# Urgent work first in a step, half of the squares on ScalarE, and one ring of ten rooms

### What is the reference?

```python
xn = layernorm(x)                                  # x: 16 x 512 x 256
qg, kv = split_heads(xn @ Wqg, 16), split_heads(xn @ Wkv, 16)
q, g = qg[..., :16], qg[..., 16:]                  # keys of 16, values of 64
k, v = kv[..., :16], kv[..., 16:]
q, k, v = l2norm(q), l2norm(k), l2norm(v)
attn = square(relu(einsum('bhid,bhjd->bhij', q, k)))
out = tanh_norm(einsum('bhij,bhjd->bhid', attn, v)) * tanh(silu(g))
attention = out.reshape(b, n, 16 * 64) @ Wout
# experts: route each token to 4 of 16 by sigmoid scores, in 2 of 4 groups
h = silu(xn @ gate_w[e].T) * (xn @ up_w[e].T)
routed = sum(weight[t, e] * (h @ down_w[e].T) for the four e of token t)
shared = mlp(xn, sh_gate_w, sh_up_w, sh_down_w)
x + attention + routed + shared
```

### Which lines change?

Five edits. Within a step, VectorE, ScalarE and GpSimd take their pieces by a rank (`RANK`): rectifying first, then `take` and `sqh`, then the pieces that empty a bank or hand half-precision parts on, then the rest, and squares last. ScalarE gets every odd square outside the tile stretch and every fourth square in it. `ring` is gone: `relu` writes into `pf`, which has ten rooms, the square is written over it, and it is `relu` that waits, for the values of five steps before. `add` takes two blocks of tokens at a time and alternates between them. For the last batch gates, `WB`, `gated` and `O` are placed closer together, and two `WB` stand ahead of the first `O`. Up to that batch's gates TensorE's order is the same, and SyncE's is the same throughout.

```diff
 def by_act(n):
...
-    return n % every == every - 1
+    return n % 8 in ((1, 3, 5, 7) if every == 4 else (3, 7))
...
 def place_after(b):
...
+    last = b == B - 1
     for t in range(NP_):
-        g = base + (4 + 2 * t if t < 3 else 3 * t + 1)
+        g = base + (2 + t // 2 if last else 4 + 2 * t if t < 3 else 3 * t + 1)
         at("pe", g, "G", b, t)
         at("act", g, "gate", b, t)
     for t in range(NP_):
-        w = base + 8 + 3 * t
+        w = h + 8 + (t if last else 3 * t)
         at("pe", w, "WB", b, t)
         at("dve", w, "gated", b, t)
         at("act", w + 1, "ah", b, t)
         at("pool", w + 1, "al", b, t)
-        at("pe", w + 3, "O", b, t)
+        at("pe", w + (2 if last else 3), "O", b, t)
...
+RANK = {"relu": 0, "square": 5, "take": 2, "sqh": 2}
+RANK.update({kind: 3 for kind in ("raw", "turned", "silu", "gate", "wt", "ya", "xf", "logits", "hn", "hid", "gated", "yd",
+                                  "loqk", "hl", "al")})
...
-        out += [(step, key) for key in PLACED[engine].get(step, [])]
+        keys = PLACED[engine].get(step, [])
+        if engine in ("act", "dve", "pool"):
+            keys = sorted(keys, key=lambda key: RANK.get(key[0], 4))
+        out += [(step, key) for key in keys]
...
             def square(n):
                 dve.wait_ge(relu_done, n + 1)
-                if n // 2 >= LAG + 1:
-                    dve.wait_ge(av_step, n // 2 - LAG)
-                tt(pf[:, n % NH_, :], ring[:, n % NR_, :], ring[:, n % NR_, :], ALU.mult).then_inc(pf_dve, 1)
+                tt(pf[:, n % NH_, :], pf[:, n % NH_, :], pf[:, n % NH_, :], ALU.mult).then_inc(pf_dve, 1)
...
-                link = Chain(add_step, TOPK * n)
-                m = NB * c + k
+                done = TOPK * n
                 for j in range(TOPK):
-                    link(v.scalar_tensor_tensor(out=z, in0=yg[n % 4][:, j, :],
-                                                scalar=w_tok[:, TOPK * m + j:TOPK * m + j + 1], in1=z,
-                                                op0=ALU.mult, op1=ALU.add))
+                    for m in range(2):
+                        if j:
+                            dve.wait_ge(add_step, done - 1)
+                        w = TOPK * (NB * c + k + m) + j
+                        v.scalar_tensor_tensor(out=z[:, k + m, :], in0=yg[(n + m) % 4][:, j, :], scalar=w_tok[:, w:w + 1],
+                                               in1=z[:, k + m, :], op0=ALU.mult, op1=ALU.add).then_inc(add_step, 1)
+                        done += 1
...
             def relu(n):
                 act.wait_ge(sim_full, n + 1)
-                if n >= NR_:
-                    act.wait_ge(*squared(n - NR_))
-                a(ring[:, n % NR_, :], sim[n % 2][:, :], ACT.Relu, scale=S_SCALE).then_inc(relu_done, 1)
+                if n >= NH_:
+                    act.wait_ge(av_step, (n - NH_) // 2 + 1)
+                a(pf[:, n % NH_, :], sim[n % 2][:, :], ACT.Relu, scale=S_SCALE).then_inc(relu_done, 1)
...
-                    pool.wait_ge(add_step, TOPK * (m - 3))
+                    pool.wait_ge(add_step, 2 * TOPK * ((m - 4) // 2 + 1))
```

More of the change, by code:

```diff
@@ L55 @@
 LAG = 2
-NH_ = 2 * (LAG + 1)
-NR_ = 4
+NH_ = 10
 NW = 3
@@ L120, in place_attention @@
         g = base + s
-        if TAKE_FIRST and s % NB == 2 and g > 2:
-            at("act", g, "take", (g - 6) // STEPS, (g - 6) % STEPS // NB)
         for n in (2 * g, 2 * g + 1):
@@ L125, in place_attention @@
             at("act" if by_act(n) else "dve", g, "square", n)
[L126 to L129, removed]
+    for t in range(NP_):
+        at("act", base + NB * t + NB - 1 + LAG, "take", b, t)
 def place_heads(b):
@@ L134, in place_heads @@
     for t in range(NP_):
-        at("act", base + 4 * t + 6, "sqh", b, t)
-        at("pe", base + 4 * t + 7, "N", b, t)
-        at("dve", base + 4 * t + 7, "hn", b, t)
+        s = base + NB * t + NB + LAG
+        at("act", s, "sqh", b, t)
+        at("pe", s + 1, "N", b, t)
+        at("dve", s + 1, "hn", b, t)
 def place_unit(key, gate_step, up_step, down_step):
@@ L160, in place_after @@
     at("sp", base + 1, "xtg", b)
[L161 to L167, removed]
+    h = base + LAG - 2
+    at("dve", h + 4, "heads", b, 0)
+    at("dve", h + 4, "heads", b, 1)
+    at("dve", h + 5, "heads", b, 2)
+    at("act", h + 5, "th", b)
+    at("dve", h + 6, "heads", b, 3)
+    at("pe", h + 7, "WT", b)
+    at("act", h + 7, "wt", b)
+    last = b == B - 1
     for t in range(NP_):
-        g = base + (4 + 2 * t if t < 3 else 3 * t + 1)
+        g = base + (2 + t // 2 if last else 4 + 2 * t if t < 3 else 3 * t + 1)
         at("pe", g, "G", b, t)
@@ L177, in place_after @@
         at("pool", w + 1, "al", b, t)
-        at("pe", w + 3, "O", b, t)
+        at("pe", w + (2 if last else 3), "O", b, t)
     place_unit(("s", b, 0), base + 5, base + 6, base + 10)
-    place_unit(("s", b, 1), base + 11, base + 12, base + 16)
+    if last:
+        place_unit(("s", b, 1), base + 6, base + 7, base + 11)
+    else:
+        place_unit(("s", b, 1), base + 11, base + 12, base + 16)
     at("sp", base + 20 if b < B - 1 else base + 3, "res", b)
-    at("dve", base + 33, "fin", b)
-    at("sp", base + 34, "base", b)
+    at("dve", h + (20 if last else 33), "fin", b)
+    at("sp", h + (20 if last else 34), "base", b)
 def place_prep(c):
@@ L257, in place_sums @@
             at("pool", s - 3 + 3 * k // 2, "gather", c, k)
-            at("dve", s + 3 * k // 2, "add", c, k)
-TAKE_FIRST = False
+            if k % 2:
+                at("dve", s + 3 * k // 2, "add", c, k - 1)
 for _b in range(B):
@@ L539, in gate_room @@
                 return gate_sb[:, (NP_ * b + t) % 3, :]
-            return pf[:, t, :] if t < NH_ else ring[:, t - NH_, :]
+            return pf[:, t, :]
         def slot(b, t):
@@ L874, in finish @@
                 dve.wait_ge(res_loaded, 16 * (b + 1))
+                if b in SUM_FIRST:
+                    dve.wait_ge(add_step, NB * TOPK * (SUM_NO[b] + 1))
                 for m in range(2):
@@ L882, in add @@
                 n = NB * SUM_NO[c] + k
-                dve.wait_ge(gathered[n % 4], 64 * (n // 4 + 1))
+                for m in range(2):
+                    dve.wait_ge(gathered[(n + m) % 4], 64 * ((n + m) // 4 + 1))
                 if c in SUM_FIRST:
                     dve.wait_ge(res_loaded, 16 * (c + 1))
-                    z = y_sb[:, k, :]
+                    z = y_sb
                 else:
                     dve.wait_ge(z_loaded[LATE_NO[c] % 2], 16 * (LATE_NO[c] // 2 + 1))
-                    z = zs[LATE_NO[c] % 2][:, k, :]
-                link = Chain(add_step, TOPK * n)
-                m = NB * c + k
+                    z = zs[LATE_NO[c] % 2]
+                done = TOPK * n
                 for j in range(TOPK):
-                    link(v.scalar_tensor_tensor(out=z, in0=yg[n % 4][:, j, :],
-                                                scalar=w_tok[:, TOPK * m + j:TOPK * m + j + 1], in1=z,
-                                                op0=ALU.mult, op1=ALU.add))
+                    for m in range(2):
+                        if j:
[4 more added lines that the diff above has]
+                        done += 1
             def route(g):
@@ L1251, in relu @@
                 act.wait_ge(sim_full, n + 1)
[L1252 to L1254 removed]
+                if n >= NH_:
+                    act.wait_ge(av_step, (n - NH_) // 2 + 1)
+                a(pf[:, n % NH_, :], sim[n % 2][:, :], ACT.Relu, scale=S_SCALE).then_inc(relu_done, 1)
             def square(n):
                 act.wait_ge(relu_done, n + 1)
[L1258 to L1260 removed]
+                a(pf[:, n % NH_, :], pf[:, n % NH_, :], ACT.Square).then_inc(pf_act, 1)
             def silu(*key):
```

1 line of the change is left out of this document (removed).

### What did one profiled run look like?

One profiled execution on the slowest core, in us unless ns is written; L12 is line 12 of the kernel. 1 busy time (PEld: TensorE's weight loads), 2 busy tenths in 40 slices (PEclk: granted clock), 3 DMA queues, 4 the chain that ended last, 5 costly groups with the idle time before them and its releaser, 6 DMA issues.

```text
span 2571.4 us, 39885 instructions
## 1 busy us (share of the span) xinstructions
PE 2213.8 (86%) x12217; PEld 1047.4 (41%) x12217; DVE 1978.8 (77%) x4013; ACT 1622.2 (63%) x2874; POOL 1043.5 (41%) x908
## 2 busy tenths in 40 slices
PE   4777687678889999999999999999999888888985
PEld 3333243234334444444444444444444433333432
DVE  6998999999986776657676566676657998998853
ACT  4545555566666667666666666676766665666752
POOL 1145466566832222122222122222123677775452
PEclk8767887798899999999999999999999988898997
DMA  3435455333453453544445343443443354452130
GB/s 111 121 122 165 121 162 174 105 115 108 135 184 85 105 124 95 124 101 122 101 105 121 99 117 98 106 115 105 111 114 95 90 150 117 117 138 78 58 77 22
DMA packets 377905, 290.34 MB, mean 113 GB/s; under 512 B 246464, under 2 KB 341312, under 8 KB 377440
## 3 DMA queue, kind: packets, MB, share of 16 engines
q1 hardware_dynamic: 353120, 220.65, 32.8%
q0 software_dynamic: 24576, 67.14, 8.3%
HBM read 115.75 MB, written 113.77 MB: 89 GB/s over the span
## 4 chain that ended last, share of the span: by engine, by line
PE 44%; DVE 34%; issue 12%; POOL 4%; ACT 3%; DMA 2%; DVEq 0%; ACTq 0%; POOLq 0%; SPq 0%
PE wk L1504 23%; PE av L1596 11%; DVE pf L818 8%; PE acc L1643 4%; PE sim L1583 3%; DVE zs L893 3%; PE wk L1605 2%; DVE vf L804 2%; POOL yg L1447 2%; DVE nm_t L728 2%; ACT ring L1254 2%; DVE nm_a L780 1%; DVE gate_sb L865 1%; POOL x_rows L1433 1%; DVE qkt L811 1%
## 5 line engine op out<-in xcount | busy, mean ns | idle before, releaser
L818 DVE TENSOR_TENSOR pf<-ring 128x512 f32<-128x512 f32 x834 | 629.0, 786 | 344.8 <-ACT ring L1254 336.4
L1254 ACT ACTIVATE ring<-sim 128x512 f32<-128x512 f32 x1024 | 554.3, 594 | 398.0 <-PE sim L1583 385.7
L1596 PE MATMUL av<-pf,vf 128*64 128x512 f32 x2048 | 603.6, 670 | 10.1 <-DVE pf L818 9.6
L1422 POOL TENSOR_TENSOR al<-agg,ah 128x512 f16<-128x512 f32 x128 | 160.7, 1255 | 678.5 <-ACT ah L1329 678.0
L1415 POOL TENSOR_TENSOR hl<-hf,hh 128x512 f16<-128x512 f32 x111 | 138.3, 1246 | 468.6 <-ACT hh L1275 468.5
L1447 POOL DMA_INDIRECT yg<-y_rows,at_y x256 | 267.0, 1043 | 87.0 <-issue 68.2
L1433 POOL DMA_INDIRECT x_rows<-xs,idx x256 | 266.5, 1041 | 84.0 <-issue 67.2
L1583 PE MATMUL sim<-qkt 64*128 64x512 f16 x1024 | 222.8, 407 | 40.2 <-ACT ring L1254 35.9
L1504 PE MATMUL wk<-xg,wt_t 128*128 128x512 f16 x948 | 239.4, 390 | 10.5 <-DVE qkt L811 10.5
L1583 PEld LDWEIGHTS sim<-qkt 64*128 64x128 f16 x1024 | 52.8, 93 | 455.3 <-issue 337.7
L1504 PE MATMUL wk<-wa_h,xtp 128*128 128x512 f16 (+1 forms) x1024 | 223.0, 343 | 12.5 <-issue 9.9
(11 more groups left out here) (228 smaller groups left out, 4089.9 us busy)
## 6 DMA issues: line engine op xcount, KB each, us to landing
y_rows<-yo SPq DMA_DIRECT2D x79, 512.0 KB, 3.3
wt_t<-w_parts SPq DMA_DIRECT2D x79, 384.0 KB, 3.4
raw_b<-w_exp SPq DMA_DIRECT2D x36, 384.0 KB, 3.7
x_rows<-xr SPq DMA_DIRECT2D x17, 512.0 KB, 4.8
x_sb<-x SPq DMA_DIRECT2D x16, 512.0 KB, 4.5
x_tok<-xr SPq DMA_DIRECT2D x16, 512.0 KB, 4.5
xs<-x_tok SPq DMA_DIRECT2D x64, 128.0 KB, 2.3
y_sb<-x SPq DMA_DIRECT2D x16, 512.0 KB, 5.2
```

The costliest lines, as they stand in the source:

```text
L818: tt(pf[:, n % NH_, :], ring[:, n % NR_, :], ring[:, n % NR_, :], ALU.mult).then_inc(pf_dve, 1)
L1254: a(ring[:, n % NR_, :], sim[n % 2][:, :], ACT.Relu, scale=S_SCALE).then_inc(relu_done, 1)
L1422: tt(al[:, n % 2, :], agg[:, slot(b, t), :], ah[:, n % 2, :], ALU.subtract).then_inc(a_lo, 1)
L1596: ins = mm(av[64 * half:64 * half + 64, :], vf[h % 2][:, j, hd * DV:(hd + 1) * DV], pf[:, (2 * g + half) % NH_, :], start=(j == 0), stop=( ...
```

### How long did it take before?

| | |
|---|---|
| time of 3 runs, us | 2572.99 median, 2564.82 to 3488.87 |
| profiled execution, us | 2573.24, of which its span 2571.4 |
| TensorE busy, us | 2213.8 (86%), mean granted clock 0.907 |
| VectorE busy, us | 1978.8 (77%) |
| ScalarE busy, us | 1622.2 (63%) |
| GpSimd busy, us | 1043.5 (41%) |

### What was predicted before the run?

VectorE was taken to bound stage A, TensorE stage B, VectorE with GpSimd nearly as full stage C, and round trips the last batch. 42 + 45 + 30 + 17 = 134 us off 2573.2 gave 2439 us, range 2395 to 2505 us.

### Faster or slower?

New time over old: 0.957, so faster.

The changed kernel takes 2461.65 us (median of 4 runs, 2460.66 to 2466.55) where the kernel before takes 2572.99 us (median of three runs, 2564.82 to 2578.72; a fourth, disturbed, took 3488.87 us and is left out): a ratio of 0.957 (95% interval 0.954 to 0.961), 4.3% faster. The forecast was 2439 us in a range from 2395 to 2505 us.

What follows compares the result with a forecast made beforehand.

Steps and rivals of the forecast that it cites:

- the last batch: End of the kernel: two `WB` ahead let two rounds run at a time; 17 us, bounds 8 and 25.
- stage B: 750 to 2000 us: TensorE is full; ranked pieces save 36 us of its waits and 9 us of clock, 45 us.
- Stage A: 52 to 750 us: VectorE loses 64 squares at 0.66 us each, 42 us off the stage.
- Stage C: 2000 to 2500 us: VectorE is relieved by 35 to 73 us, GpSimd comes next; 30 us, bounds 5 and 56.
- VectorE is full there: Up to 750 us: VectorE, busy 647.8 of 698 us, is the limit and TensorE waits for it.
- Rival (2): GpSimd caps stage C (10 us instead of 30), VectorE starves in stage A (20 instead of 42): 2481 us; chance 0.12.
- rival (3): Stages A and C: late squares hold `AV`, TensorE then holds VectorE; up to 160 us lost, 2599 us; chance 0.06.
- the squares are worth nothing by themselves: Stage B: the 66 squares moved to ScalarE gain nothing, since VectorE is not full; the order counts.
- Rival (1): Stage B's waits only change name, ScalarE's late `turned` and `silu` holding TensorE: 2484 us without the 45; chance 0.16.
- The room of `relu`: `relu` waits for values of five steps before, done two steps earlier in TensorE's order; costed at nothing.
- the pair of blocks: Stage C: a gather waits for two blocks; costs 2 us where GpSimd is ahead, nothing where it is behind, as here.
- rival (4): Unlinking the `add` gains nothing, so stage C gives some 22 us instead of 30: 2447 us; chance 0.08.

Runs made afterwards that it cites:

- e8: The changed kernel with the ranks only from step 128 on, the order of before ahead of that: 2459.44 us, 0.956.
- e10: e8 with three of four squares on ScalarE in stage A, 64 more: 2442.6 us, 0.949.
- e3: The changed kernel with the ranks only in steps 128 to 392, the order of before elsewhere: 2470.14 us, 0.960.
- e1: The changed kernel with the squares shared as before (every fourth, every eighth on ScalarE): 2517.95 us, 0.978.
- e5: The changed kernel with squares ranked right behind the urgent pieces, ahead of the unranked ones, instead of last: 2477.98 us, 0.963.
- e2: The kernel before with the new sharing of squares alone: 2522.06 us, 0.980.
- e7: The changed kernel with `al` of batches 11 to 14 on VectorE instead of GpSimd: 2443.56 us, 0.951.
- e6: The changed kernel with every `add` waiting for the one before it again, pairs of blocks kept: 2482.11 us, 0.964.
- e4: The changed kernel with `LAG` 3 instead of 2, which also moves `take`, `sqh`, `heads` and `WB` by a step: 2596.13 us, 1.0086.

### Why was the prediction right, and where its sum was off?

The forecast held in sign and range, and in its mechanism in stage B and the last batch. Stages A and C gave 33 us less than forecast, each for a step that was wrong; B, the last batch and the start gave 11 us more. That the sum was only 21.5 us too high is in part luck.

**Stage A, 42 us, measured 19.** This term failed, and at its first step. VectorE's busy time fell as worked out from the earlier trace rows, by 38.9 us by the windows (44 us without the rank). But "VectorE is full there" was read as "each microsecond off it is one off the stage". The 50 us in which it was not busy were spread over its 1726 instructions, 29 ns each; in the trace 18 of them are waits of over 0.12 us, and what is left is 19 ns for each. After the change the waits are 37 us. 64 squares fewer took 44 us off VectorE and 25 us off the stage (`e8`), 64 more took 35 and 13 (`e10`): 0.57, then 0.39 of what was removed. What comes next are the other engines in turn: VectorE waits for rectified scores, TensorE for scores and for pieces of VectorE. Rival (2) had this mechanism for A (20 us instead of 42); its chance was too small, its other half (10 us in C) did not come.

The other 6.3 us are rival (3): squares last do hold `AV` in stage A, 26 times and 80.6 us. Its price was read as if such a wait cost its length; removed, it was worth 6.3 us (`e3`, `e8`), since TensorE then waits for scores instead, and without the rank C1 was 5.6 us longer (`e3`), not shorter. That is far from the 134 us from which on it would have made the kernel slower.

**Stage B, 45 us, measured 51.3.** Right in mechanism and in both parts: TensorE's waits of the earlier trace rows went from 51.1 to 15.6 us, 35.5 us where 36 were forecast, and its busy time fell by 15.6 us (9 were forecast) as the clock went to 1.00: 51.1 us together. `e1` shows that it is the order with the ring and not the squares (39.1 us), `e5` that it needs the squares behind everything (20.7 us lost). No run has the new ring without the rank in B; that the rank does it is argued from the names of the waits that went, all of pieces of rank 3. The step "the squares are worth nothing by themselves" there was wrong by a little: 8.5 us in `e2`, with three rows still there:

```profile
PE wk L1504 <- DVE qkt L811: 25.0, 24, 1.3
PE wk L1504 <- DVE gate_sb L865: 13.7, 8, 1.7
PE wk L1504 <- DVE an_a L838: 8.1, 8, 1.0
```

TensorE was busy 7.5 us less there, at a clock of 0.99. On top of the order the squares gave 12.2 us. Rival (1) is one row of ScalarE, 4.8 us. The room of `relu` cost nothing in B: none of TensorE's rows there is for scores.

**Stage C, 30 us, measured 20.2.** VectorE was relieved by 61 us in C1 and 14 in C2, 75 us where 35 to 73 were forecast: the adds took 27.5 us less (26 forecast), the squares 51.5 us (35 to 47 forecast). GpSimd came next, as forecast; its share rose from 84% to 89% and VectorE got waits. The term was mis-sized: of the 56 us that GpSimd had free from 2034 to 2382 us, 30 us were to go. 21 us of them went (334 - 298.4 = 35.6 are free still), but its own work and its transfers grew by 7 us, so this stretch is 14 us shorter; 6 us came ahead of it and in C2. `e7` shows what moving `al` off GpSimd is worth, 22.6 us in C1 and C2.

The prediction also left a wait out. It costed the pair of blocks for the gathers alone, at nothing; but an `add` now waits for the second block's rows, and that is where VectorE's 30.5 us at `zs` come from. `e2`, with as many squares gone and single blocks, waits 6.6 us in C1:

```profile
DVE zs L893 <- DMA yg<-y_rows,at_y: 6.6, 6, 1.7
```

What this costs the stage stays open, since no run has unlinked adds on single blocks. C1 and C2 together take 491.4 us before, 474.4 us with the squares alone (`e2`), 471.2 us in the changed kernel, and 475.8 and 467.9 us in `e8` and `e10`, whose edits leave C as it is. So the squares alone gave 17.0 us, and what order, ring, pairs and missing links gave beyond that is no more than profiles of the same code differ by.

Against rival (4), the links were not free: put back, they cost 20.4 us in C1 and C2 (`e6`). Its time for C, 22 us, is nearly what came, for another reason than its own.

**The last batch, 17 us, measured 20.2.** The `al` come every 2.4 to 3.2 us from the third on, forecast 2.6 to 3.35, and the gain lies between the 17 us taken and the upper bound of 25. `e1` has it (60.5 us) and `e2` hasn't (81.3 us), so it is not the squares. `e3`, with the table, the ring and the adds but without the rank there, takes 64.6 us: so some 4 us are the rank's, and most of the rest the table's by the closer rounds of `al`; no run has the table alone. The clock rose with it, from 0.77 to 0.91: TensorE was busy 49.8 us before and 41.1 us after, with as many products within two.

What stays open, besides the pairs: why C2 is 105 us in some kernels and 109 in others that differ only in stage A (`e8` and the changed kernel), and what stage A would take with a later `AV` alone, since `LAG` moved the heads too.

### What carries over to other kernels?

The relief of an engine that is 93% busy did not come back whole: 0.57 of it here, and 0.39 of the next, with the other engines of the same loop at 58 and 76%. As an estimate for such a loop, cost a removal at half of it, and look for what its next wait will be. A wait row is not a price: 80.6 us of waits were worth 6.3 us, because in a list that runs in order the engine would have stood a little later for something else; on the engine that bounds a stage, 35.5 us of waits less were worth all of it, and 15.6 us of clock besides. Order work by who waits for it where one engine has time to spare, and try it stage by stage, since an order that helps in one stage cost 6 us in another. Where two pieces are taken together to do without a link, cost the wait for the later of the two as well.

### What did the runs show of the hardware?

The link between dependent operations has a price on VectorE: 240 `add` of 128 x 256 in C at 0.41 us without a wait on their neighbour and 0.52 us with it, and the stages were 20.4 us longer with the links. The Trainium skill (VectorE: DVE Perf Modes, section "The DRAIN you can't avoid") says that leaving out the semaphores saves nothing, eight copies took the same time either way. The runs here disagree for these adds, of which each signals its end in both kernels and only the wait for the neighbour is left out, and they decide.

TensorE's clock followed some of its waits and not others. In stage B of the kernel before it stood at the lower level for 41 us, in eight stretches, and each of these begins during or just behind one of the eight waits for `gated` (the second of the earlier trace rows), as the one of the earlier trace rows does. TensorE's clock from 874 to 882 us:

```profile
874.00:882.00 8.00, 6.32 (x20) 0.57 0.74 182
```

None begins at the 24 waits for transposes, the largest row. `e2` keeps the eight waits for `gated`, has no row for `yd` ahead of them, and has 20 us at the lower level; the changed kernel has none in B, and its busy time for the same 7023 products is 15.6 us less. With `AV` a step later (`e4`) it is 118 us in B, a mean of 0.95, and 54.7 us more busy time for as many products within five.
